# A transformer layer on one core: the softmax denominators as four rows of sums, and two reorderings around them

### What does this kernel compute?

```python
def reference(x, Wq, Wkv_down, Wk_up, Wv_up, Wo, w_gate, w_up, w_down):
    xn = _layernorm(x)
    q = (xn @ Wq.T).reshape(b, t, 8, 64)
    kv_latent = xn @ Wkv_down.T
    k = (kv_latent @ Wk_up.T).reshape(b, t, 8, 64)
    v = (kv_latent @ Wv_up.T).reshape(b, t, 8, 64)
    attn = softmax(einsum('bqhd,bkhd->bhqk', q, k) * 64 ** -0.5, axis=-1)
    out = einsum('bhqk,bkhd->bqhd', attn, v).reshape(b, t, 512) @ Wo.T
    # feed-forward on the same xn; activations and weights go to 4-bit floats
    # and back in blocks of 16 before each product
    h = silu(fp4_linear(xn, w_gate)) * fp4_linear(xn, w_up)
    return x + out + fp4_linear(h, w_down)
```

### What does the change do?

The denominators: instead of sixteen matmuls with `key_sum` as the loaded weights and one moving column, there are four, each with a 128x32 block of ones as weights and 256 columns of `key_sum` moving, on four column tiles of TensorE. Each quarter of the PSUM partitions then holds one row of 256 sums, repeated 32 times. VectorE inverts 128x256 values instead of 128x8, and the store to DRAM takes four partitions of 256 values. The sums are issued right after `weigh` instead of after the fourth query scores. VectorE's reciprocal now stands ahead of the third maximum, and its normalising product behind the fourth. On TensorE the projection of the queries stands between the first and the second key scores, and ScalarE's `exp(1)` behind its copy of the queries.

```diff
@@ tiles
-        lat_tok = sb("lat_tok", [P, 2, CH, R + 2])
+        lat_tok = sb("lat_tok", [P, 2, CH, R])
-        inv_den = sb("inv_den", [P, 2, T // R])
+        inv_den = sb("inv_den", [P, 2, T // 2])
+        ones = sb("ones", [P, QR])                    # QR = P // 4
-        inv_rows = nc.dram_tensor("inv_rows", (2, 2, T), F32).ap()
+        inv_rows = nc.dram_tensor("inv_rows", (2, 4, T // 2), F32).ap()
@@ sync, slot
-                    sp.dma_start(inv_rows[m.c % 2].rearrange("v (p j) -> (v p) j", p=R), inv_den[:, m.c % 2, :]).then_inc(inv_stored, 16)
+                    sp.dma_start(inv_rows[m.c % 2], inv_den[0:P:QR, m.c % 2, :]).then_inc(inv_stored, 16)
...
-                                     inv_rows[m.c % 2, v:v + 1, :].broadcast_to([R, T])).then_inc(inv_spread, 16)
+                                     inv_rows[m.c % 2, 2 * v:2 * v + 2, :].rearrange("k q -> (k q)").unsqueeze(0).broadcast_to([R, T])).then_inc(inv_spread, 16)
@@ scalar, slot
                 exp(0)
-                exp(1)
                 m = q_pair(t)
                 if m is not None:
...
                     act.activation(qp_hi[:, :], m1[:, :], ACT.Copy).then_inc(q_hi_done, 1)
+                exp(1)
                 exp(2)
@@ vector, slot: the order after scales(h, ...)
-                scaled_pair: on = po * inv_b
                 q_pair:      qp_lo
+                weighed_pair: dve.reciprocal(inv_den[:, m.c % 2, :], m2[:, 0:T // 2])
                 down_chunk:  acc += m0
                 max_rows(t, 2)
                 max_rows(t, 3)
-                weighed_pair: dve.reciprocal(inv_den[:, m.c % 2, :], m2[:, 0:T // R])
+                scaled_pair: on = po * inv_b
@@ tensor, weights_sum
-                    for j in range(T // R):
-                        for v in range(2):
-                            last = pe.matmul(m2[v * R:(v + 1) * R, j:j + 1],
-                                             key_sum[:, v, :].rearrange("p (q j) -> p q j", j=T // R)[:, :, j],
-                                             lat_tok[:, s.c % 2, 0, R:R + 1], start=True, stop=True)
+                    for k in range(4):
+                        last = pe.matmul(m2[k * QR:(k + 1) * QR, 0:T // 2], ones[:, :],
+                                         key_sum[:, k // 2, k % 2 * T // 2:(k % 2 + 1) * T // 2], start=True, stop=True)
@@ tensor, slot
                 weigh(t)
+                weights_sum(t)
                 key_scores(t, 0)
-                key_scores(t, 1)
...
                     limbs(m1[:, :], [...]).then_inc(q_psum, 1)      # q_pair
+                key_scores(t, 1)
...
                 query_scores(t, 2)
                 query_scores(t, 3)
-                weights_sum(t)
                 key_scores(t, 2)
```

More of the change, by code:

```diff
@@ L81, in transformer_layer @@
     QH = 4
+    QR = P // 4
     CH = T // P
@@ L778, in slot @@
                     scales(h, h_small[:, t.c % 2, :, :], h_scales, t)
+                m = q_pair(t)
+                if m is not None:
+                    dve.wait_ge(q_hi_done, m.n(1, 1))
+                    if m.any():
+                        for u in range(2):
+                            dve.wait_ge(q_lo_placed[u], m.n(16))
+                    dve.tensor_tensor(qp_lo[:, :], m1[:, :], qp_hi[:, :].bitcast(F32), ALU.subtract).then_inc(q_lo_done, 1)
+                m = weighed_pair(t)
+                if m is not None:
+                    dve.wait_ge(den_psum, m.n(1, 1))
+                    if m.any(1, -1):
+                        dve.wait_ge(inv_stored, m.n(16, -16))
+                    dve.reciprocal(inv_den[:, m.c % 2, :], m2[:, 0:T // 2]).then_inc(inv_done, 1)
+                d = down_chunk(t)
+                if d is not None:
+                    a = acc[:, d.over(CH).c % 2, d.c % CH, :]
+                    dve.wait_ge(res_loaded[d.c % CH], d.over(CH).n(16, 16))
+                    dve.wait_ge(down_psum, d.n(1, 1))
+                    dve.tensor_tensor(a, m0[:, 0:D], a, ALU.add).then_inc(down_taken, 1)
+                max_rows(t, 2)
+                max_rows(t, 3)
                 m = scaled_pair(t)
@@ L787, in slot @@
                     dve.tensor_tensor(on[:, :], po[:, :], inv_b[:, :], ALU.mult).then_inc(on_done, 1)
[L788 to L810, removed]
                 if n is not None:
@@ L853, in _ @@
             dve.memset(hq[:, :, HALF:NB * P], 0.0).then_inc(ones_ready, 1)
-            dve.memset(lat_tok[:, :, :, R:R + 2], 1.0).then_inc(ones_ready, 1)
+            dve.memset(ones[:, :], 1.0).then_inc(ones_ready, 1)
             dve.memset(wd_hi[:, :, NB - 1, :].bitcast(F32), 0.0).then_inc(ones_ready, 1)
@@ L1037, in weights_sum @@
                 if m is not None:
-                    s = m.over(PAIRS)
                     if t.plus(-2).within(SLOTS) or t.plus(1).within(SLOTS):
```

### What does the profiler show before the change?

The page is one execution under the profiler, slowest core; times in us unless marked ns, Lnnn a source line. Parts: engine busy times, 40 slices in busy tenths (PEclk is TensorE's granted clock), DMA queues, the critical chain, the costliest instruction groups (busy, mean ns, idle before and its releaser), DMA issues.

```text
span 1679.7 us, 28564 instructions
## 1 busy us (share of the span) xinstructions
PE 1557.5 (93%) x9446; PEld 1214.1 (72%) x9446; DVE 1052.3 (63%) x2472; ACT 716.5 (43%) x1574; POOL 1214.2 (72%) x1336
## 2 busy tenths in 40 slices
PE   1489999999999999999999999999999999999997
PEld 1366787777778777777877777777777777787676
DVE  7677666666666666666566656756666675655452
ACT  3444444344444444444444443434444443444332
POOL 7568867777787777778687776868777776765664
PEclk9789999989999899999999998999999999998998
DMA  3022222221222122122122212212222221221210
GB/s 111 22 54 62 64 60 52 73 56 49 69 64 62 47 76 61 41 71 64 52 58 76 59 50 65 61 48 64 67 54 52 77 63 46 58 61 42 55 51 26
DMA packets 82273, 98.27 MB, mean 59 GB/s; under 512 B 21712, under 2 KB 48848, under 8 KB 82128
## 3 DMA queue, kind: packets, MB, share of 16 engines
q1 hardware_dynamic: 82128, 96.45, 22.2%
HBM read 37.16 MB, written 8.65 MB: 27 GB/s over the span
## 4 chain that ended last, share of the span: by engine, by line
PE 71%; DMA 9%; DVE 7%; ACT 4%; issue 3%; SPq 3%; POOL 2%; POOLq 0%; DVEq 0%; ACTq 0%
PE m L869 28%; PE po L1030 13%; PE m L1046 8%; PE mx L969 7%; DMA inv_b<-inv_rows 7%; PE st L997 6%; PE st L998 4%; PE m L981 2%; DMA q_hi<-qp_hi 2%; DVE qp_lo L794 1%; DVE row_max L721 1%; SPq L423 1%; SPq L428 1%; ACT neg_max L622 1%; PE m L985 1%
## 5 line engine op out<-in xcount | busy, mean ns | idle before, releaser
L606 ACT ACTIVATE probs<-st 128x512 f32<-128x512 f32 x512 | 279.7, 593 | 425.6 <-PE st L998 425.4
L721 DVE TENSOR_REDUCE row_max<-mx 128x1 f32<-128x512 f32 x512 | 328.2, 682 | 136.7 <-PE mx L969 135.8
L516 POOL TENSOR_TENSOR key_sum<-key_sum,probs 128x512 f32<-128x512 f32 x256 | 328.7, 1284 | 37.8 <-ACT probs L606 1.8
L1030 PE MATMUL po<-probs,lat_tok 128*64 128x512 f32 x1024 | 233.8, 598 | 0.0
L969 PE MATMUL mx<-lat,q_hi 128*128 128x512 f32 x512 | 188.6, 437 | 46.9 <-DVE row_max L721 32.0
L997 PE MATMUL st<-q_hi,lat 128*128 128x512 f32 x512 | 232.0, 453 | 0.1
L998 PE MATMUL st<-q_lo,lat 65*128 65x512 f32 x512 | 213.5, 417 | 0.0
L614 ACT ACTIVATE hid<-m 128x352 f32<-128x352 f32 x128 | 59.4, 464 | 319.8 <-PE m L869 319.8
L533 POOL TENSOR_TENSOR h_norm<-h_norm,h_magic 128x352 f32<-128x352 f32 x128 | 110.0, 859 | 115.3 <-ACT h_magic L633 115.3
L869 PE MATMUL m<-wgu_hi,xt_hi 128*128 128x352 f32 x512 | 180.4, 352 | 1.9 <-DVE acc L801 1.0
L526 POOL TENSOR_TENSOR on_lo<-on,on_hi 128x512 fp32r<-128x512 f32 x64 | 81.7, 1277 | 137.6 <-ACT on_hi L647 137.6
(11 more groups left out here) (179 smaller groups left out, 3511.4 us busy)
## 6 DMA issues: line engine op xcount, KB each, us to landing
q_hi<-qp_hi SPq DMA_DIRECT2D x256, 128.0 KB, 2.3
q_lo<-qp_lo SPq DMA_DIRECT2D x128, 128.0 KB, 2.3
inv_b<-inv_rows SPq DMA_DIRECT2D x128, 128.0 KB, 2.9
x_in<-in_L_attn_x_dram SPq DMA_DIRECT2D x64, 128.0 KB, 2.3
acc<-in_L_attn_x_dram SPq DMA_DIRECT2D x64, 128.0 KB, 2.1
out_dram<-acc SPq DMA_DIRECT2D x32, 256.0 KB, 2.9
q_lo<-neg_max SPq DMA_DIRECT2D x128, 2.0 KB
inv_rows<-inv_den SPq DMA_DIRECT2D x64, 4.0 KB, 1.4
```

Of the source, the lines that this page charges most:

```text
L516: pool.tensor_tensor(total, first, last, ALU.add).then_inc(sum_step, 1)
L606: act.activation(probs[:, t.c % 2, kc, :], st[kc % 2][:, :], ACT.Exp).then_inc(exp_done, 1)
L721: dve.tensor_reduce(row_max[:, u.c % 2, qc:qc + 1], mx[qc % 2][:, :], AX.X, ALU.max).then_inc(mx_taken, 1)
L1030: last = pe.matmul(po[v * R:(v + 1) * R, :], lat_tok[:, s.c % 2, kc, 0:R], probs[:, v, kc, :], start=(kc == 0), stop=(kc == CH - 1))
```

### How long did it take before?

| what | value |
|---|---|
| time of the three runs, median | 1680.28 us |
| profiled execution, own time | 1681.53 us |
| its span | 1679.7 us |
| TensorE matmul (PE) busy | 1557.5 us, 93% |
| TensorE weight load (PEld) busy | 1214.1 us, 72% |
| GpSimd (POOL) busy | 1214.2 us, 72% |
| VectorE (DVE) busy | 1052.3 us, 63% |
| ScalarE (ACT) busy | 716.5 us, 43% |
| granted TensorE clock, mean | 0.935 |
| chain that ended last | PE 71%, DMA 9%, DVE 7%, ACT 4% |
| in it: PE m L1046 | 8% |
| in it: DMA inv_b<-inv_rows | 7% |

### What was expected?

TensorE, busy 93% of the span, was taken to bound the kernel. 1680 - 95 (sums) - 90 (clock) + 35 (query waits, GpSimd and VectorE holding TensorE up) = 1530 us, range 1475 to 1600.

### Faster or slower?

The kernel now needs 10.8% less time.

The changed kernel takes 1496.68 us (median; 1496.23 to 1497.88) against 1679.68 us (1666.06 to 1684.63): a ratio of 0.892, 95% interval 0.887 to 0.898, or 183 us less. The forecast was 1530, range 1475 to 1600.

The account below looks back on a forecast made before the run.

Parts of the forecast that it names:

- The sums themselves: On TensorE: 64 pairs at 2.09 us, 133.6 us in all, become about 0.6 us each, removing 95 us.
- The clock: On TensorE: half-speed stretches, some 218 us near 64 one-column blocks, cost 105 to 109 us; about 90 us comes back.
- The longer reciprocal: On VectorE: about 1.6 us for 256 columns, mostly hidden because in even slots VectorE waits there for TensorE.
- the 35 us given back: Loss on TensorE: queries wait more often for hidden units, and GpSimd and VectorE start to hold it up; 35 us together.
- The first half: On TensorE: queries, now ahead of the second key scores, wait more often for hidden units; part of the 35 us.
- The second half: With slot pairs shortened from 25 to 22 us, GpSimd (busy 19) and VectorE hold TensorE up; part of the 35 us.
- one reason: On VectorE: moving the product behind the maxima frees it from 121 us of waiting for `inv_b`; no gain was stated.

### Why was the prediction right, and which term was off?

The main cause of the 183 us is the new form of the sums. With it alone, all orders as before, the kernel took 1529.6 us, 150 us less. It works in two ways, and the forecast had both.

- *The sums themselves* were to fall by 95 us. They fell by 92.7, from 133.6 to 40.9 us, or from 2.09 to 0.64 us for a pair, near the 0.6 assumed. The old form loaded weights for each single column, and these loads alone kept their unit busy for 128.2 us; in the new form they take 10.1.
- *The clock* was to give back about 90 us. The half-speed time fell from 218 to 48 us, which is worth 85, and the matmuls outside the sums lost 80.9 us of busy time. That the form of the block is the reason, and not its length, is shown at the new place: with the four-tile sums issued four times over, 123.8 us of them, the clock stayed at 1.00 through the middle of the run; with the one-column sums there it was 0.98, with 13 falls, and at their old place 0.94, with 42 falls. Which trait of the one-column form does it (columns, width of the weights, number of tiles) was not separated. The estimate took nearly the whole 218 us as falls behind the 64 sum blocks. Some 170 us of it lay in the middle, in 42 falls of which 37 began within 4 us of the start of a block; the other 48 lay in the lead-in and the tail, and remain. There is little to win there.
- *The longer reciprocal* was put at about 1.6 us and called mostly hidden. It took 1.73 us, and VectorE, at 80%, still waits 30 us for the sums in front of it.
- *The term that was off* is the 35 us given back for queries that wait for the hidden units and for GpSimd and VectorE filling up. The first half came as said: TensorE's wait for the hidden units at the queries' projection grew from 5.3 to 24.7 us. The second half did not: GpSimd is at 81% and VectorE at 80% of the span, and TensorE at 93% as before. And TensorE's wait ahead of the query scores shrank from 46.9 to 11.4 us, so that its idle time fell by 10.0 us instead of growing. This swing of 45 us, less 2 us that the sums and 9 that the clock gave short of the forecast, is the 33 us between 1530 and the measured time. The forecast had named one reason, VectorE freed from 121 us of waiting for the spread denominators, and put no number on it. With the normalising product put back alone, the kernel took 1519.8 us: that move is worth 23 us, and with it undone the wait ahead of the query scores is 20.9 us. The new form alone, without the move, already brings that wait to 31.3. Putting the query projection back alone gave 1493.8 us, no measurable difference; its two waits cancel.

The forecast did not see that moving the one-column sums would by itself have held part of the clock. With only their place changed, the kernel took 1620.9 us at a clock of 0.956 to 0.966 instead of 1684.3 at 0.932 to 0.939; with all orders changed and the old sums it took 1574.4. The gains of the parts overlap in the clock and must not be added: 150 us for the form alone and 105 for the orders alone, against 183 together. Why the block behind the product into `po` brings the clock down less often than behind the query scores stays open: both neighbours keep TensorE busy, and no run separated them. The remaining 10 us or so between the form alone and the whole (33, less the product's 23) were not taken apart either.

The Trainium skill's page TensorE: Matmul & The Clock Gate, in the section on the HAM clock gate, says that a monitor of TensorE's busy-ness sets the clock, and warns of idle gaps. The trace shows a fall without such a gap: in the windows from 795 to 801 us, right ahead of one, the engine counts as fully busy, with 20 matmul records in one of them, and the clock falls all the same. The page TensorEngine Tiling (Array Packing), section Instruction Overhead, says that a matmul with one moving column takes as long as one with 60; no run here has 60 columns, but the trace points the same way: a one-column record took 65 ns (133.6 us over 2048), more than the 54 ns of one of 256 columns in the repeated rounds on four tiles.

### What carries over to other kernels?

Let a sum over partitions move the data and hold the ones. Here, on four column tiles, the same sums took 0.64 us instead of 2.09, and the clock no longer fell behind them; fewer tiles were not tried. Read the granted clock in windows around any block of matmuls with hardly any columns, since a busy share of 1.00 hides it; and when two parts of a change cure the same ill, time each alone before crediting either. Try an instruction that waits for a transfer at the end of an in-order engine's list: here, moving one VectorE product behind two maxima gave 23 us with no work removed.

### What was not expected of the hardware?

Four column tiles take columns twice as fast as two. In the kernel with the sums four times over, a further round of eight records of 256 columns costs 0.43 us of TensorE's busy time, or 0.054 us a record, where the product into `po` on two tiles takes 0.228 us for 512 columns: half the columns at a quarter of the time. A first round costs 0.64.

The spread of the times follows the clock. Five runs of the kernel before, on one chip, went from 1671.0 us at a mean clock of 0.940 to 1684.0 at 0.931; four runs of the changed kernel lie within 1.7 us, at 0.984 to 0.986.

A small VectorE instruction can last as long as the GpSimd instruction beside it. One of one element per partition, 354 ns in the mean before, is 550 after. Its mean does not follow GpSimd's share: it is 790 ns at 78% in the kernel with the sums four times over, against 550 at 81%. Of its 64 records in the changed kernel, 34 take 0.16 us; the other 30 take 0.2 to 1.3 us, and each of them ends within 0.04 us of the end of a GpSimd instruction. One pair from the timeline (start us, us, engine, line):

```profile
714.06 1.28 POOL L518 TENSOR_TENSOR key_sum<-probs 128x512 f32<-128x512 f32 x1
714.13 1.22 DVE L755 TENSOR_TENSOR rstd<-mean_var,rstd 128x1 f32<-128x1 f32 x1
```

It ends at 715.35, the addition at 715.34. The Trainium skill's page Trainium Architecture — The Big Picture, section What this means for kernel authors, describes an exclusive lock on ports that VectorE and GpSimd share, which this pair of rows would fit; no run here isolated it.
